# Routing logits of a two-layer conditioned LoRA network made with tokens on the partitions, behind the convolution

### Which function is being tuned?

```python
# x: (32, 32, 512); layer 0: long convolution, then a base product plus LoRA experts
def _L0_ffn_ref(x, base_w, base_b, A, B, router_w):        # x: output of the convolution
    base_out = jnp.einsum('bsi,oi->bso', x, base_w) + base_b
    res_hidden = jnp.einsum('bsi,ri->bsr', x, A)            # rank 64
    logits = jnp.einsum('bsi,ei->bse', x, router_w)         # 16 experts
    probs = jax.nn.softmax(logits, axis=-1)
    topw, topi = jax.lax.top_k(probs, 2)
    topw = topw / (jnp.sum(topw, axis=-1, keepdims=True) + 1e-06)
    combine = jnp.sum(jax.nn.one_hot(topi, 16, dtype=x.dtype) * topw[..., None], axis=-2)
    delta = jnp.einsum('bse,bsr,eor->bso', combine, res_hidden, B)
    return base_out + delta * 0.5
x = x + _L0_ffn_ref(_L0_cond_ref(x, ...), ...)              # _L0_cond_ref: masked convolution along the sequence
x = x + _L1_ffn_ref(_L1_cond_ref(x, ...), ...)              # paged attention, 32 heads; then 8 LoRA experts
```

### Which lines change?

The logits parts between the convolution groups, their two copies by ScalarE and the eight transposes are gone. Behind the last group, once all of M_Y is masked, 32 products make the logits with a 128x128 piece of M_Y as the stationary operand and the 16 columns of the router as the moving one; they land in bank 0 with tokens on the partitions. Both products with A follow. ScalarE runs one small exponential ahead of time, and the exponential of the logits stands ahead of its copies of the A products. On TensorE the base product (0, 0) moves behind the transposes of the routing weights.

```diff
-            def logits_part(g):
-
-                pe.wait_ge(conv_cp, g + 1)
-                for j in range(NJ):
-                    last = mm(bank(g // 4, P, (g % 4) * P, rows=E0), v(small, j * 152 + P, [1, E0]),
-                              v(M_, M_Y + j * TOK + g * 4, [S, B], [1, 4]), j == 0, j == NJ - 1)
-                last.then_inc(lgt_done, 1)
+            def token_logits():
+
+                pe.wait_ge(conv_cp, 8)
+                for t in range(NT):
+                    for j in range(NJ):
+                        last = mm(bank(0, E0, t * E0), v(M_, M_Y + j * TOK + t * P, [1, P]),
+                                  v(small, j * 152 + P, [1, E0]), j == 0, j == NJ - 1)
+                last.then_inc(lg_done, 1)
...
                     if g == 0:
                         pe.wait_ge(tp_act, 8)
                         pe.wait_ge(tp_dve, 8)
-                    else:
-                        logits_part(g - 1)
-            logits_part(7)
+            token_logits()
...
                 last.then_inc(rh_done, 1)
-                if half == 0:
-                    pe.wait_ge(lgt_cp, 2)
-                    for t in range(NT):
-                        last = tp(bank(4, E0, t * E0), v(M_, M_LG + t * P, [1, P], rows=E0), E0)
-                    last.then_inc(lg_done, 1)
...
             base_product(0, 3)
             pe.wait_ge(lx_ok, 1)
-            base_product(0, 0)
             keys_part(0)
             weights_to_experts(0, E0)
+            base_product(0, 0)
             pe.wait_ge(rh_cp, 2)
...
+            nc.scalar.activation(stat[:, 49:50], cst[:, C_S:C_S + 1], ACT.Exp)
+
...
-            for half in range(2):
-                act.wait_ge(lgt_done, half * 4 + 4)
-                copy(v(M_, M_LG + half * 16, [4, 4], [S, B], [1, 4], rows=E0),
-                     v(PS, half * 512, [P, 4], [4, B], [1, 4], rows=E0)).then_inc(lgt_cp, 1)
-
...
+            exp_logits(0, E0)
             for half in range(2):
                 act.wait_ge(rh_done, half + 1)
                 copy(wide(A_, A_RH + half * 512), bank(5 + half)).then_inc(rh_cp, 1)
-            exp_logits(0, E0)
...
-                lg = v(PS, (1 if n else 4) * 512, [e, NT], [1, e])
+                lg = v(PS, n * 512, [e, NT], [1, e])
```

More of the change, by code:

```diff
@@ L168, in adaln_program @@
         chain = sem("chain")
-        len_ok, mask_ok, lgt_done, lgt_cp = (sem(n) for n in ("len_ok", "mask_ok", "lgt_done", "lgt_cp"))
+        len_ok, mask_ok = sem("len_ok"), sem("mask_ok")
         par_t, par_c, exp_arg, exp_ok = (sem(n) for n in ("par_t", "par_c", "exp_arg", "exp_ok"))
```

### What does the profiler show before the change?

The page is one execution under the profiler, slowest core; times in us unless marked ns, Lnnn a source line. Parts: engine busy times, 40 slices in busy tenths (PEclk is TensorE's granted clock), DMA queues, the critical chain, the costliest instruction groups (busy, mean ns, idle before and its releaser), DMA issues.

```text
span 1369.0 us, 31161 instructions
## 1 busy us (share of the span) xinstructions
PE 1338.1 (98%) x8789; PEld 1202.8 (88%) x8789; DVE 937.6 (68%) x2778; ACT 957.4 (70%) x2778; POOL 598.7 (44%) x673
## 2 busy tenths in 40 slices
PE   4999999999999998999999999999999999999999
PEld 4967788888888888999999999999999998888876
DVE  6344767777777707888888888888888875333344
ACT  4213379999999837899988989889888984323321
POOL 2100013333333477777777777777777720000000
PEclk9999999999999999999999999999999999999999
DMA  6809975554664397888888888888888883445201
GB/s 193 304 20 234 273 229 169 181 186 156 201 197 139 109 304 260 300 286 278 288 301 296 281 287 286 299 302 282 281 285 298 296 272 108 122 142 155 83 1 62
DMA packets 233401, 299.35 MB, mean 219 GB/s; under 512 B 29210, under 2 KB 168026, under 8 KB 233346
## 3 DMA queue, kind: packets, MB, share of 16 engines
q1 hardware_dynamic: 202130, 193.93, 44.1%
q0 software_dynamic: 31216, 104.73, 22.7%
HBM read 236.59 MB, written 62.01 MB: 218 GB/s over the span
## 4 chain that ended last, share of the span: by engine, by line
PE 61%; issue 26%; POOL 7%; DVE 3%; DMA 1%; ACT 1%; POOLq 0%; SPq 0%; ACTq 0%; DVEq 0%
PE PS L669 52%; PE PS L666 9%; POOL x1T L599 4%; POOL A_ L621 2%; DVE R_ L1564 1%; DMA M_<-in_L_cond_v_cache,idc 1%; DVE A_ L1564 1%; DVE A_ L1561 1%; ACT R_ L1183 0%; DMA A_<-in_L_cond_log_dt 0%; POOL M_ L643 0%; POOL A_ L632 0%; DVE M_ L1567 0%; DVE A_ L1567 0%; POOLq L596 0%
## 5 line engine op out<-in xcount | busy, mean ns | idle before, releaser
L669 PE MATMUL PS<-R_ 128*128 128x512 f32 (+2 forms) x3112 | 767.9, 390 | 2.2 <-DVE R_ L1564 1.8
L669 PEld LDWEIGHTS PS<-R_ 128*128 128x128 f32 (+1 forms) x3112 | 555.4, 188 | 93.9 <-issue 5.3
L1183 ACT ACTIVATE M_<-PS 128x512 f32<-128x512 f32 (+1 forms) x487 | 269.3, 554 | 136.6 <-PE PS L666 64.7
L1564 DVE TENSOR_TENSOR R_<-A_,R_ 128x416 fp32r<-128x416 f32 (+1 forms) x344 | 229.5, 668 | 162.8 <-ACT R_ L1183 160.7
L1183 ACT ACTIVATE R_<-A_ 128x416 fp32r<-128x416 f32 (+1 forms) x344 | 202.4, 598 | 153.1 <-PE PS L669 145.2
L666 PE MATMUL PS<-cst,M_ 128*128 128x128 f32 x1632 | 251.1, 275 | 8.0 <-DMA M_<-in_L_ffn_gate_w 2.4
L621 POOL DMA_INDIRECT A_<-scratch_kT,idc x212 | 222.4, 1049 | 59.8 <-issue 55.5
L599 POOL TENSOR_TENSOR x1T<-x1T 128x512 f32<-128x512 f32 x80 | 103.1, 1289 | 291.7 <-DVE x1T L1564 291.6
L666 PEld LDWEIGHTS PS<-cst,M_ 128*128 128x128 f32 x1632 | 192.5, 142 | 17.5 <-issue 5.7
L669 PE MATMUL PS<-M_ 128*128 128x128 f32 (+1 forms) x1344 | 197.1, 291 | 2.3 <-DMA M_<-in_L_cond_v_cache,idc 1.6
L669 PE MATMUL PS<-M_,A_ 128*128 128x128 f32 (+3 forms) x1536 | 198.9, 275 | 0.0
(11 more groups left out here) (109 smaller groups left out, 1065.7 us busy)
## 6 DMA issues: line engine op xcount, KB each, us to landing
A_<-scratch_kT SPq DMA_DIRECT2D x300, 128.0 KB
scratch_qT<-M_ SPq DMA_DIRECT2D x32, 512.0 KB, 2.9
M_<-scratch_qT SPq DMA_DIRECT2D x32, 512.0 KB
scratch_oT<-M_ SPq DMA_DIRECT2D x30, 512.0 KB
A_<-scratch_oT SPq DMA_DIRECT2D x8, 1920.0 KB, 10.6
M_<-in_L_cond_k_cache SPq DMA_DIRECT2D x8, 1024.0 KB, 9.6
scratch_kT<-A_ SPq DMA_DIRECT2D x8, 1024.0 KB, 10.2
M_<-in_L_cond_Wq SPq DMA_DIRECT2D x8, 1024.0 KB, 7.5
```

What stands on the lines that cost most here:

```text
L669: return nc.tensor.matmul(o, l, r, start=start, stop=stop)
L1183: return nc.scalar.activation(o, i, ACT.Copy)
L1564: return ve.tensor_tensor(o, a, b, op)
```

### How long did it take before?

| | |
|---|---|
| median of 3 runs | 1371.08 us (1367.84 to 1373.97) |
| profiled execution, own time | 1370.89 us |
| its span | 1369.0 us |
| TensorE busy | 1338.1 us (98%) |
| VectorE, ScalarE, GpSimd busy | 937.6, 957.4, 598.7 us |
| mean granted clock | 0.998 of full speed |

### Faster or slower?

New time over old: 1.003, so close to no change.

The changed kernel takes 1375.39 us (median of 13 runs, 1373.81 to 1378.57) against 1371.59 us for the kernel before, timed beside it in 13 runs. The ratio is 1.003, 95% interval 1.0017 to 1.0043: slower by about 4 us. The forecast was 1369.5 us. Ratios and their intervals are formed from fast executions alone and need not be the quotients of the medians beside them.

The account below looks back on a forecast made before the run. TensorE, busy 103.50 of 106 us, was taken as the bound; its terms -7.9 + 7.3 + 1.1 - 0.4 came to about zero, and 1.5 us of shorter waits gave 1369.5 us, range 1366.0 to 1373.0.

Parts of the forecast that it names:

- the sum on TensorE: Over the changed stretch, TensorE's removed work, added work, new wait and lost wait: -7.9 + 7.3 + 1.1 - 0.4, about zero.
- removed work: Eight logits parts between convolution groups, 0.91 us each, about 7.3 us, and eight small transposes, about 0.6 us, leave TensorE.
- added work: 64 new logits instructions with 16 columns behind the convolution, at about the convolution's 0.117 us each: some 7.3 us.
- one new wait: TensorE now waits behind the last convolution group for VectorE's masking, formerly under the seventh logits part: about 1.1 us.
- one lost wait: TensorE's wait of 0.4 us for the routing weights goes, with logits ready about 5 us sooner.
- the 0.13 us that the prediction allowed at most: Upper price of one new logits product instruction in the slower case, 1 us more in all.
- The way to a slower kernel: Convolution groups, 0.9 us closer each, outrun their operands, and new products cost their maximum: about 1373.5 us; over 0.5% slower 0.04.
- The earlier movement: Routing weights stored about 5 us sooner; TensorE's waits for keys and Wq shrink by 1.5 us of 2.7 us.

### Why was the prediction wrong?

The prediction was 1369.5 us, slightly faster, and a kernel slower by over 0.5% was given 4%. Measured were 1375.39 against 1371.59 us, ratio 1.003 (1.0017 to 1.0043), slower and outside the range of 1366 to 1373.

**The main cause.** The 64 new logits instructions stream only 16 columns each, and in one unbroken run they bring TensorE's granted clock down from 2.4 to 1.2 GHz for about 14 us (76.7 to 90.3 us). The products with A behind them pay too. Logits and A products take 20.75 us. With 128 columns in each logits instruction, and nothing else changed on TensorE, the clock stays full, they take 14.12 us, and the whole kernel takes 1369.84 against 1370.58 us, ratio 0.9992 (0.9979 to 1.0005). The 6.6 us between them are 3.6 us in the logits and 3.0 us in the A products (10.05 against 7.03 us); the two ratios differ by 0.38%, or 5.2 us of the whole.

**The step that failed** is the sum on TensorE (removed work, added work, one new wait and one lost wait, together about zero). It priced 64 narrow instructions at 0.114 us, about the pace of the convolution's instructions, and left every other instruction at the speed that it had in the trace of before, where the clock was 1.00 throughout the stretch. That the new work might change the clock had no term. The price was fair at the full clock: eight narrow instructions took 0.84 us in a run that kept it, which makes 6.7 us for 64, and 64 with 128 columns took 7.25 us. With the fall the 64 took 10.86 us, 0.17 us each, more than the 0.13 us that the prediction allowed at most. The A products, which had no term, took 3.0 us more than at the full clock.

**The removed work** was sized too low: about 7.9 us for the old logits parts and the eight small transposes. From the start of the convolution to the first base product TensorE took 45.08 us before (43.33 to 88.41) and 43.90 us with 128-column logits (46.44 to 90.34), though the latter has 7.25 us of logits and 1.11 us of waiting of its own. So some 9.5 us went. A part of the difference is in the reading: the prediction took a logits part as what the row of 3.76 us leaves, but rows overlap the next one's start, and without the parts the groups followed each other every 3.6 us (21.63 us for six), not 3.76.

**The way to a slower kernel** that the prediction thought strongest was that the convolution, closing up, would reach its operands before they land. TensorE did wait for them, 0.22 us, which is not the cause.

**The idle 1.1 us** ahead of the logits was foreseen as a wait (1.11 us measured) and priced rightly as that. It is not needed for the fall: with it filled by extra products of 256 columns the kernel took the ratio 1.003 (1.0015 to 1.0044), and in its profile the clock fell the same way. But it may not be harmless. With narrow logits and A products in turn and the wait left in, the clock fell 2 us after the first narrow instruction and stayed at half for 27 us, ratio 1.0097 (1.0062 to 1.0132); with the wait filled, the same mixture ran at full clock throughout, ratio 1.0011 (1.0001 to 1.0021). So an unbroken run of 64 narrow instructions brings the clock down by itself, and pieces of eight between A products did so with the idle time ahead and not with wide products in its place. Whether the idle time counts there, or the missing wide work, is not shown.

**The earlier movement.** The prediction had the routing weights stored about 5 us sooner, and took 1.5 us of gain from it in shorter waits for keys and for Wq. The stores before, in the changed kernel and with 128-column logits:

```profile
98.86 0.33 SPq L367 DMA_DIRECT2D scratch_cwT<-M_  x1
100.75 0.33 SPq L367 DMA_DIRECT2D scratch_cwT<-M_  x1
96.76 0.33 SPq L367 DMA_DIRECT2D scratch_cwT<-M_  x1
```

In the changed kernel they came 1.9 us later, since the slow clock had eaten the lead. With the clock kept the lead was there: the store came 50.3 us behind the start of the convolution (46.44 us) instead of 55.5 us (43.33 us), and the expert products began 69.9 us behind it, against 71.7 us. Still the whole kernel gained nothing that can be measured, ratio 0.9992 (0.9979 to 1.0005). In its profile the wait for Wq was gone and that for keys was 0.7 us instead of 1.1, but that for values grew from 1.6 to 2.0 us. The kernel before with only the changes of order (the early exponential, the exponential of the logits ahead of the copies of the A products, the base product (0, 0) behind the transposes of the routing weights) brought those transposes from 96.75 to 92.71 us and gave 0.9995 (0.9982 to 1.0008); TensorE's wait of 1.6 us for Wq went, and the one for values became 2.1 us. The 1.5 us that were counted on, a share of 2.7 us with no row behind it, lie inside these intervals and are neither shown nor ruled out.

**The exponential.** Its table load of 1.28 us stood in the routing chain before:

```profile
89.22 1.28 ACT L1259 ACT_TABLE_LOAD   x1
```

Behind the change the exponential follows VectorE directly (85.30 us). The Trainium skill, "ScalarE: Activation LUTs", section "What ACT_TABLE_LOAD costs", gives about 1.28 us for the load itself, and the trace agrees. It was all but off the path: of the routing chain TensorE waited for 0.43 us before, the rest lay under base products, and this wait went as predicted.

**The fall without a gap.** In the run with the wait filled the rows have TensorE busy for 3.00 of 3.00 us at a clock of 0.58, and for 6.00 of 6.00 us at 0.50. The Trainium skill, "TensorE: Matmul & The Clock Gate", section "Why this matters for your kernels", ties throughput drops in mid-kernel to gaps in which TensorE is idle. This trace differs, and the measurement decides: here TensorE lost the clock while it was at work without a gap, in instructions of few columns.

The old logits left the clock at 1.00. There the 16 experts were the stationary operand and 128 tokens streamed, and they stood in groups of eight instructions between convolution products. That fits the cause, but both width and placing differ, and which of them kept the clock stays open.

### What carries over to other kernels?

Turning a small product round, so that the wide operand becomes the stationary one and only 16 columns stream, makes TensorE look as busy as before, at nearly the same price for each instruction while the clock holds. Look at the granted clock of that stretch, and at the wide products behind it, as these pay as well. Where such a run can't be avoided, stream more columns than are needed: 64 instructions with 128 columns took 7.25 us here, against 10.86 us with 16 at the fallen clock; 64 columns were too few. Wide work in turn with the narrow also held the clock, but only with wide products in place of the idle time just ahead, and the kernel was then no faster than before. And an engine's lead of some microseconds off the path (5 us at the store here) gave nothing that could be measured.

### What did the runs show of the hardware that I had not expected?

- The granted clock fell from 1.00 to 0.50 while TensorE was at work without a gap: in runs of 64 instructions with 16 columns, and with 64 columns (there in four of five executions, by their mean clock of 0.992 to 0.994), not with 128.
- It came back in the A products of 512 columns, about 5.8 us behind their start (84.45 to 90.3 us); but where such A products stood in turn with narrow logits, it did not come back for 24 us (74.2 to 98.1 us).
- At the full clock an instruction with 16 columns and a 128x128 weight load took 0.105 us (eight in 0.84 us), one with 128 columns 0.113 us (7.25 us / 64): the columns in between are nearly free.
